# A stage of its own for the rotated attention of an eight-step transformer kernel

**Profile.** The page is one execution under the profiler, slowest core; times in us unless marked ns, Lnnn a source line. Parts: engine busy times, 40 slices in busy tenths (PEclk is TensorE's granted clock), DMA queues, the critical chain, the costliest instruction groups (busy, mean ns, idle before and its releaser), DMA issues. The chain is left out here.

```text
span 2535.5 us, 34388 instructions
## 1 busy us (share of the span) xinstructions
PE 2397.6 (95%) x11680; PEld 1923.6 (76%) x11680; DVE 1142.2 (45%) x1942; ACT 911.6 (36%) x2388; POOL 873.4 (34%) x660
## 2 busy tenths in 40 slices
PE   7999999999999979998999998979999999997999
PEld 5888888888888868886777776657777777776787
DVE  6322323232222344435443444566766567666322
ACT  5533344343334321114444543534433344333000
POOL 3323131331313067752322321134544345333441
PEclk9999999999999989998999999989999999999999
DMA  4111020210201032301100001121101111001111
GB/s 145 54 35 57 14 70 12 58 46 25 62 8 54 0 121 94 99 33 38 29 12 22 21 4 44 69 61 38 34 24 33 37 37 33 25 21 30 50 46 41
DMA packets 56961, 110.09 MB, mean 43 GB/s; under 512 B 7632, under 2 KB 12240, under 8 KB 56784
## 3 DMA queue, kind: packets, MB, share of 16 engines
q1 hardware_dynamic: 51440, 93.96, 12.6%
q0 software_dynamic: 3024, 11.01, 1.2%
q10 hardware_dynamic: 2448, 4.52, 0.5%
HBM read 107.37 MB, written 2.10 MB: 43 GB/s over the span
## 5 line engine op out<-in xcount | busy, mean ns | idle before, releaser
L64 PE MATMUL ps<-l_wo_hi,l_heads_hi 128*128 128x512 f32 (+1 forms) x640 | 260.0, 406 | 26.6 <-DVE all_x L800 16.7
L64 PE MATMUL ps<-all_xn_hi,l_wq_hi 128*128 128x512 f32 (+1 forms) x640 | 258.5, 404 | 0.0
L67 PE MATMUL ps<-all_xn_hi,l_wq_lo 128*128 128x512 f32 (+1 forms) x640 | 252.3, 394 | 0.0
L68 PE MATMUL ps<-all_xn_lo,l_wq_hi 128*128 128x512 f32 (+1 forms) x640 | 252.2, 394 | 0.0
L68 PE MATMUL ps<-l_wo_lo,l_heads_hi 128*128 128x512 f32 (+1 forms) x640 | 250.4, 391 | 0.0
L67 PE MATMUL ps<-l_wo_hi,l_heads_lo 128*128 128x512 f32 (+1 forms) x640 | 250.1, 391 | 0.0
L462 POOL TENSOR_TENSOR l_probs<-l_probs,l_recip 128x512 f32<-128x512 f32 (+1 forms) x96 | 127.3, 1326 | 313.4 <-DVE l_recip L778 313.4
L1281 POOL TENSOR_TENSOR l_probs<-l_probs,l_recip 128x512 f32<-128x512 f32 x64 | 66.7, 1042 | 483.2 <-DVE l_recip L1563 483.0
L64 PEld LDWEIGHTS ps<-l_wo_hi,l_heads_hi 128*128 128x128 f32 (+1 forms) x640 | 120.2, 188 | 66.4 <-issue 29.0
L64 PE MATMUL ps<-all_ctx_hi,l_wk_hi 128*128 128x512 f32 (+1 forms) x352 | 145.3, 413 | 8.3 <-POOL l_wk_lo L445 8.3
L1553 DVE TENSOR_TENSOR l_probs<-ps,l_bias 128x512 f32<-128x512 f32 x64 | 44.2, 691 | 219.3 <-PE ps L1353 219.2
(11 more groups left out here) (270 smaller groups left out, 5789.9 us busy)
## 6 DMA issues: line engine op xcount, KB each, us to landing
l_stage<-in_l_wq SPq DMA_DIRECT2D x64, 256.0 KB, 2.6
l_stage<-in_l_wo SPq DMA_DIRECT2D x64, 256.0 KB, 2.6
glu_scales<-in_glu_scale SPq DMA_DIRECT2D x21, 512.0 KB, 4.1
glu_stage<-in_glu_w POOLq DMA_DIRECT2D x21, 512.0 KB, 5.0
l_stage<-in_l_wv SPq DMA_DIRECT2D x40, 256.0 KB, 2.6
l_stage<-in_l_wk SPq DMA_DIRECT2D x40, 256.0 KB, 2.6
moe_stage<-in_experts SPq DMA_DIRECT2D x32, 256.0 KB, 2.6
l_stage<-in_l_wq SPq DMA_DIRECT2D x16, 192.0 KB, 2.4
```

What stands on the lines that cost most here:

```text
L64: ins = nc.tensor.matmul(out, wh, xh, start=first, stop=False)
L67: nc.tensor.matmul(out, wl, xh, start=False, stop=False)
L68: return nc.tensor.matmul(out, wh, xl, start=False, stop=last)
```

**Starting point.**

- median of three runs: 2537.45 us (2536.03 to 2539.08)
- the profiled execution's own time: 2537.16 us
- its span in the trace: 2535.5 us
- TensorE busy: 2397.6 us (95%)
- VectorE, ScalarE, GpSimd busy: 45%, 36%, 34%
- first and last start of the rotation's crossed part (L712): 1693.8 and 2291.2 us
- last addition of the output to the tokens (L800) starts at: 2328.3 us

**Computes.**

```python
q = _rope((query @ wq).reshape(bs, s, 32, 128).transpose(0, 2, 1, 3))   # query = layernorm(x)
k = _rope((key @ wk).reshape(bs, s, 8, 128).transpose(0, 2, 1, 3))      # key = value = ctx_4096
v = (value @ wv).reshape(bs, s, 8, 128).transpose(0, 2, 1, 3)
scores = jnp.einsum('bhgqd,bhkd->bhgqk', q.reshape(bs, 8, 4, s, 128), k) / jnp.sqrt(jnp.float32(128))
masked = jnp.where(mask[:, None, None].astype(bool), scores, -1000000000.0)
w = jax.nn.softmax(masked, axis=-1)
out = jnp.einsum('bhgqk,bhkd->bhgqd', w, v)
x = x + out.transpose(...).reshape(bs, s, 32 * 128) @ wo
```

**Change tried.** The third attention leaves the shared `attention_phase` for a function of its own. Its first group has its own order of steps, in which the norm is woven: M are the scales of the norm, X a tile (normed by ScalarE alone, turned by TensorE into the two output banks, split), Y a piece of the first weights, G the mask. Keys and values are loaded first and their high halves come from ScalarE. T and A share two banks in turn, the output has two. The groups behind the first have a new order. Waits of TensorE for a bank go by the operation that read it, not by a count that VectorE raises later. The scale of the scores is multiplied into a second pair of rotation tables for the queries, and no longer applied in the exponential and to the maximum. The text of the first group stands outside of the loop on every engine.

```diff
-L3 = Attention(
-    "l3", groups=8, dh=128, shared_kv=True, on_latents=False, scale=float(1 / np.sqrt(np.float32(128))),
-    bias=False, mask="float", rope=True,
-    order="aK0 aHK0 aQ0 W0 aHQ0 aQ1 aHQ1 aQ2 aV0 aHQ2 aS0 aE0 aQ3 aHQ3 aS1 aU0 aN0 aS2 aE1 W1 bV0 aN1 aS3 aT0 "
-          "aE2 aN2 bK0 aE3 aN3 aT1 bHK0 bQ0 W2 aT2 bHQ0 bQ1 aT3 bHQ1 bQ2 aA0 W3 bHQ2 bQ3 bS0 aA1 bS1 bE0 aO0 "
-          "bHQ3 bN0 aA2 bS2 W4 bE1 aO1 bN1 aA3 bT0 W5 bS3 bE2 bN2 bT1 bE3 bN3 aO2 bT2 W6 bU0 W7 bT3 aO3 bA0 "
-          "bA1 W8 bO0 bA2 bO1 bA3 bO2 bO3 W9")
...
+LAST_FIRST_GROUP = (
+    "aM0 Y0 aX0 Y1 Y2 aX1 aK0 Y3 Y4 aX2 aX3 aV0 bX0 aU0 Y5 bV0 aG0 bK0 aQ0 aQ1 bX1 aS0 aQ2 bX2 aS1 bU0 bX3 aQ3 aE0 "
+    "aN0 aE1 aE2 W0 aS2 aN1 bQ0 aN2 aS3 bQ1 aT0 bQ2 W1 bS0 aN3 aT1 aE3 aT2 bQ3 aT3 W2 bS1 aA0 W3 bS2 aA1 bE0 bE1 "
+    "bS3 bN0 aA2 aO0 aO1 bE2 aA3 bE3 bN1 bN2 bN3 bT0 aO2 W4 bT1 bT2 bT3 aO3 bA0 bA1 bO0 bA2 W5 W6 bA3 bO1 W7 bO2 W8 "
+    "bO3 W9 ")
+LAST_GROUPS = (
+    "aK0 aQ0 aQ1 aQ2 aS0 aV0 aE0 aS1 aU0 aQ3 aN0 aE1 W0 aN1 aS2 bV0 W1 aS3 aE2 aN2 aT0 aN3 bQ0 aE3 W2 aT1 bK0 W3 "
+    "aT2 aT3 bQ1 aA0 bU0 bS0 aA1 bE0 bQ2 bS1 aO0 bE1 bN0 bN1 bS2 bQ3 W4 aA2 aO1 bE2 aA3 bS3 bT0 bN2 bN3 bT1 aO2 bE3 "
+    "bT2 bT3 W5 aO3 bA0 bA1 W6 bA2 bO0 bO1 bA3 W7 bO2 W8 bO3 W9 ")
+
+
+def last_attention_phase(nc, G, d):
...
+    NJ, NG, dh = 4, 8, P
+    FIRST, REST = in_steps(LAST_FIRST_GROUP), in_steps(LAST_GROUPS)
+    KINDS, TURNED = ("K", "Q"), ("K", "V", "U", "Q")
+    HEADS = 2 * NJ
+    ROTATED = HEADS + 2
+    STAGES, NW, NY = 5, 10, 6
+    PROJ, SCORE, TURN, OUT = 0, 2, 4, 6
+    P_RING, H_RING = 4, 2
+    SCALE = float(1 / np.sqrt(np.float32(dh)))
...
+        def turn_bank(steps, step):
+            return TURN + count(steps, "TA", step) % 2
...
+        def norm_slot(tile):
+            return probs[:, tile % P_RING, :]
...
+        def each_group(eng, group):
+            group(0, FIRST, True)
+            with eng.Fori(1, NG - 1) as g:
+                group(g, REST, True)
+            group(NG - 1, REST, False)
...
+            def low_half(n, place):
+                _, hi, lo = piece(n)
+                pool.wait_ge(w_hi, place + 1)
+                nc.gpsimd.tensor_tensor(lo, stage[:, (NY + n) % STAGES, :], hi.bitcast(F32), ALU.subtract).then_inc(w_ready, 1)
+                pool.wait_ge(w_ready, place + 1)
+                pool.sem_inc(stage_free, 1)
...
+            def bank_turned(g, steps, step):
+
+                uses = [s for s in steps if s[1] in "TA"]
+                at = uses.index(step)
+                if at < 2 and steps is FIRST:
+                    return
+                half, kind, n = uses[at - 2]
+                before = 0 if at >= 2 else 1
+                if kind == "T":
+                    pe.wait_ge(turned_out, (g - before) * HEADS + head_no(half, n) + 1)
+                else:
+                    pe.wait_ge(heads_out, (g - before) * B + batch_no(half, n) + 1)
+
...
+                        if at_start and kind == "Q" and n == 0:
+                            pe.wait_ge(xn_out, HB * (half + 1))
+                        job(g, steps, half, kind, n)
+                    elif kind == "X":
+                        pe.wait_ge(h_ready, m + 1)
+                        if m >= 2:
+                            pe.wait_ge(xn_out, m - 2 + 1)
+                        for c in range(C):
+                            col = slice(c * P, (c + 1) * P)
+                            last = nc.tensor.transpose(G.ps[:, OUT + m % 2, col], norm_slot(m)[:, col], G.ident[:])
+                        last.then_inc(xn_turned, 1)
+                    elif kind == "S":
+                        made = max(rotated_no(steps, (half, "Q", n)), rotated_no(steps, (half, "K", 0)))
+                        pe.wait_ge(rotated_out, g * ROTATED + made + 1 + 2)
+                        pe.wait_ge(score_free, g * HEADS + i + 1)
+                        for b in range(HB):
+                            col = slice(b * P, (b + 1) * P)
+                            last = nc.tensor.matmul(G.ps[:, SCORE + i % 2, col], q[:, n, col], k[:, half, col],
+                                                    start=True, stop=True)
...
+                        bank_turned(g, steps, (half, kind, n))
+                        pe.wait_ge(probs_ready, g * HEADS + i + 1)
...
+                    elif kind == "O":
+                        if m == 0:
+                            pe.wait_ge(w_ready, g * NW + NY + NJ)
+                            if at_start:
+                                pe.wait_ge(xn_out, B)
+                        pe.wait_ge(heads_out, g * B + m + 1)
+                        pe.wait_ge(added, g * B + m + 1)
+                        for j in range(NJ):
+                            last = product(nc, G.ps[:, OUT + m % 2, :],
+                                           at(heads, ALL, m % H_RING, slice(j * P, (j + 1) * P)),
+                                           at(wo, ALL, j), j == 0, j == NJ - 1)
+                        last.then_inc(projected, 1)
...
+            def high_half(n, place):
+                a.wait_ge(staged[(NY + n) % STAGES], place)
+                nc.scalar.copy(piece(n)[1], stage[:, (NY + n) % STAGES, :]).then_inc(w_hi, 1)
+
+            def normed(tile):
+                nc.scalar.activation(norm_slot(tile), G.x[:, tile, :], ACT.Identity, bias=shift[:, tile:tile + 1],
+                                     scale=rstd[:, tile:tile + 1]).then_inc(h_ready, 1)
...
+                        normed(0)
+                    elif kind == "X":
+                        if m + 1 < B:
+                            if m + 1 >= P_RING:
+                                a.wait_ge(xn_turned, m + 1 - P_RING + 1)
+                            normed(m + 1)
+                        a.wait_ge(xn_turned, m + 1)
+                        nc.scalar.copy(G.xn[0][:, :, m * P:(m + 1) * P],
...
+                            pj = probs[:, i % P_RING, b * P:(b + 1) * P]
+                            last = nc.scalar.activation(pj, pj, ACT.Exp, bias=neg_max[:, n, b:b + 1],
+                                                        accum_out=sums[:, n, b:b + 1])
...
+                by_cos, by_sin = (q_cos, q_sin) if kind == "Q" else (cos, sin)
+                if steps is FIRST and m == 0:
+                    dve.wait_ge(table_in, 32)
+                    nc.vector.tensor_scalar(q_cos[:], cos[:], SCALE, None, ALU.mult).then_inc(scaled, 1)
+                    nc.vector.tensor_scalar(q_sin[:], sin[:], SCALE, None, ALU.mult).then_inc(scaled, 1)
+                if steps is FIRST and kind == "Q" and n == 0:
+                    dve.wait_ge(scaled, 2)
+                nc.vector.tensor_tensor(straight[:, m % 2, :].rearrange(by_tok, b=HB), src.rearrange(by_tok, b=HB),
+                                        by_cos[:].unsqueeze(1).to_broadcast([P, HB, P]), ALU.mult)
+                for to, of in ((0, rows), (rows, 0)):
+                    last = nc.vector.tensor_tensor(
+                        crossed[to:to + rows, m % 2, :].rearrange(by_tok, b=HB), src[of:of + rows, :].rearrange(by_tok, b=HB),
+                        by_sin[of:of + rows, :].unsqueeze(1).to_broadcast([rows, HB, P]), ALU.mult)
+                last.then_inc(crossing, 1)
...
+                        nc.vector.tensor_reduce(neg_max[:, n, :], pj, AX.X, ALU.max, negate=True).then_inc(max_ready, 1)
...
-    lambda nc, G, d, out: attention_phase(nc, G, d, L3),
+    lambda nc, G, d, out: last_attention_phase(nc, G, d),
```

More of the change, by code:

```diff
@@ L1894, in _, with count, job_no, rotated_no @@
                     tile_stats(nc, G, n)
+LAST_FIRST_GROUP = (
[4 rows of a table added]
+LAST_GROUPS = (
[3 rows of a table added]
+def last_attention_phase(nc, G, d):
[8 more added lines that the diff above has]
+    SCALE = float(1 / np.sqrt(np.float32(dh)))
+    with ExitStack() as ctx:
+        t = Tiles(nc, ctx, "l3")
+        wq, wk, wv = t.pair("wq", [P, C, NJ * dh]), t.pair("wk", [P, C, dh]), t.pair("wv", [P, C, dh])
+        wo = t.pair("wo", [dh, NJ, D])
+        stage = t.sb("stage", [P, STAGES, D])
+        q, k = t.sb("q", [dh, NJ, HALF]), t.sb("k", [dh, 2, HALF])
+        straight, crossed = t.sb("straight", [P, 2, HALF]), t.sb("crossed", [P, 2, HALF])
+        valuesT, v = t.sb("valuesT", [dh, HALF]), t.pair("v", [P, 2, HB * dh])
+        probs = t.sb("probs", [P, P_RING, HB * P])
+        probsT = t.pair("probsT", [P, NJ, HB * P])
+        heads = t.pair("heads", [dh, H_RING, NJ * P])
+        neg_max, sums, recip = (t.sb(n, [P, NJ, HB]) for n in ("neg_max", "sums", "recip"))
+        cos, sin, q_cos, q_sin = (t.sb(n, [P, P]) for n in ("cos", "sin", "q_cos", "q_sin"))
+        mask_add = t.sb("mask_add", [P, B, P], BF16)
+        mean_var = t.sb("ln_mean_var", [P, B, 2])
+        var_eps, root, rstd, shift = (t.sb("ln_" + n, [P, B]) for n in ("var_eps", "root", "rstd", "shift"))
+        mask_raw = t.sb("mask_raw", [P, B * P])[:]
+        staged = [t.sem(f"staged{s}") for s in range(STAGES)]
```

(304 more changed lines are left out.)

**Forecast.** TensorE was taken to set the pace, stopping for buffers and order. Eight groups at 5 us (40 us) and 6 us from the opening gave 2537 - 46 = 2491 us; the forecast was 2492 us, between 2476 and 2512.

**After the run.** New time over old: 0.9843, so faster.

| | before | after |
|---|---|---|
| median | 2537.24 us (2536.03 to 2539.08, 4 runs) | 2497.64 us (2495.69 to 2499.24, 4 runs) |
| ratio | | 0.9843 (0.9826 to 0.9860) |
| span in the trace | 2535.5 us | 2497.6 us |
| first key product of the attention starts at | 1688.31 us | 1678.69 us |
| first key product of its second group | 1769.75 us | 1761.80 us |

The kernel is 39.6 us faster. The last row is the distance between first key products of one group and the next: (2214.99 - 1761.80) / 6 after, (2248.35 - 1769.75) / 6 before.

A forecast was written before the change was run, and what follows sets the result against it.

The forecast's parts named there:

- banks and order together give 5 us in each of eight groups: Rotated attention's groups: shared and doubled banks plus a new order remove two thirds of 7.5 us a group, 40 us altogether.
- estimated floor of 72: TensorE in one attention group: products, scores and transposes alone need some 72 us of nearly 80, by the author's estimate.
- the 7.5 us: Each attention group: TensorE time above its estimated need, of which two thirds, 5 us, were expected to go.
- the scale, moved into the tables, adds nothing but slack, as VectorE isn't the limit: Attention heads: dropping a small VectorE operation from each by scaling the tables gains no time, only slack.
- 6 us from the opening: First group: 36 key and value products, 8 us, move under the norm; queries start little earlier; 6 us counted.
- one wait stays at the group's end, at the third head product, whose bank the first has just left: End of an attention group: TensorE still waits there for that bank; no size was given.
- The strongest way against it: New order only trades waits and unrolled first group stalls TensorE on instructions: ends at 2545 us; chance of slower 0.03.
- The sum of 46 us: Whole kernel: 40 us from the eight groups and 6 us from the opening, taken off 2537 us.

**Why the prediction was nearly right, and where it wasn't.**

**The main cause: banks.** The change makes the kernel 39.6 us faster (2537.24 to 2497.64 us), and what carries most of it is that turned probabilities and the output no longer have a single PSUM bank each. With the banks of before, and the order of before in all groups but the first, the new stage took 2531.38 us; the added banks alone, the order still that one, brought it to 2497.20 us. Per group that is 78.07 us against 75.36 us. In the trace TensorE's 16.1 us of waits for the split of the turned probabilities and 13.2 us for the addition of the output shrank to 0.7 us and to none. How much of it is the second bank for turning and how much the second one for the output was not run.

The group's 4.24 us (79.77 to 75.53 us), step by step. The last column is what TensorE waits in a group for the split of the turned probabilities and for the addition of the output (the sum over six groups, divided by six):

| what is added | us a group | step | those waits, us a group |
|---|---|---|---|
| kernel before | 79.77 | | 3.6 |
| the stage in its new function, with banks, order and scale of before | 78.61 | -1.16 | 3.0 |
| scale in the rotation tables | 78.07 | -0.54 | 2.8 |
| two shared banks for transposes and heads, two for the output | 75.36 | -2.71 | none |
| new order of the groups | 75.53 | +0.17 | none |

The steps hold in this order; another order could share them out otherwise. What the banks give is what was left of these waits, and the two steps above them shorten the same waits.

**Step: banks and order together give 5 us in each of eight groups.** The mechanism was right for the banks, the size too large, and half of the named cause, the order, did nothing. Banks and order gave 2.5 us in a group of the loop. I took two thirds of everything between the group's 80 us and an estimated floor of 72, though the waits that the profile listed for the two single banks came to 3.7 us a group (29.3 us in eight). With these waits gone a group still takes 75.5 us, 3.5 us above that floor. If the floor is right, nearly half of the 7.5 us never was the banks'; 0.6 us of it came as a wait for GpSimd's normalisation. The new order was credited too: with the banks of before it took 2585.98 us, 49 more than the kernel before, as it sets transposes and outputs side by side; with the added banks the old order took 2497.20 us and the new one 2497.64 us.

**Step: the scale, moved into the tables, adds nothing but slack, as VectorE isn't the limit.** Wrong. With the scale back in the exponential and on the maximum the changed kernel took 2503.63 us, 6.0 us more, and a group 0.5 us more. VectorE is busy for 52 of a group's 80 us and far from the limit, but it is the engine that frees what TensorE waits for, and one in-order queue: every operation ahead of a low half or an addition delays it. With the scale back, 0.3 us of the 0.5 us are a set of transposes that waits for such a low half.

**What the prediction left out.** The listing of the change had it: TensorE now waits directly for the operation that reads a projection bank, where VectorE used to wait for its own rotation or split and then raise a count. The timeline of VectorE before, at the end of two rotations:

```profile
1957.92 1.39 DVE L712 TENSOR_TENSOR l_crossed<-ps,l_sin 64x512 f32<-64x512 f32 x2
1959.47 0.18 DVE L778 RECIPROCAL l_recip<-l_sums 128x4 f32<-128x4 f32 x1 [0.15 <-DVE l_crossed L712]
...
1971.73 1.39 DVE L712 TENSOR_TENSOR l_crossed<-ps,l_sin 64x512 f32<-64x512 f32 x2
1973.42 0.69 DVE L764 TENSOR_TENSOR l_probs<-ps,l_mask_add 128x512 f32<-128x512 f32 x1 [0.29 <-PE ps L535]
```

and in the new stage with banks and order of before:

```profile
1960.31 1.39 DVE L2264 TENSOR_TENSOR l_crossed<-ps,l_sin 64x512 f32<-64x512 f32 x2
1961.73 0.18 DVE L2307 RECIPROCAL l_recip<-l_sums 128x4 f32<-128x4 f32 x1
...
1973.61 1.39 DVE L2264 TENSOR_TENSOR l_crossed<-ps,l_q_sin 64x512 f32<-64x512 f32 x2
1975.03 0.69 DVE L2300 TENSOR_TENSOR l_probs<-ps,l_mask_add 128x512 f32<-128x512 f32 x1
```

The next operation follows the rotation after 0.03 us instead of 0.15 us (four of a group's ten rotations) or 0.30 us (two of them); behind the other four VectorE waits longer for TensorE in both kernels. The row with 0.29 us names a set of scores, but the set that it needs started at 1970.74 us and takes 0.81 us. With 0.24 us behind one split of the values that is 1.3 us of VectorE's time in a group. And nearly all of the 1.16 us arise where TensorE waits for what VectorE's queue makes: laid side by side, a group of the kernel before falls behind one of the new function by 0.8 us at sets of transposes, behind reciprocals and low halves, and by 0.3 us at output products, behind the addition. So this wait is the likeliest owner of the 1.16 us. It is argued from these lines; a kernel that differs in this wait alone wasn't run, and the new function also keeps its keys and values in other shapes.

**Step: 6 us from the opening.** Keys and values of the first group were to run under the norm. Right in its mechanism: the first product started 9.6 us earlier, the first query product 1.1 us later. With keys and values put behind the norm again the kernel took 2506.81 us, 9.2 us more, so the weave was worth 3 us more than forecast. That does not add to the gain in full, as without it opening and first group are not shorter than before, added banks or not: counted from the last product of the stage before, the second group's first key product starts after 100.9 us in the kernel before, 101.3 us without the weave and 92.2 us in the changed kernel. From that product on, the two traces share out 38.6 us like this: 8.6 us up to the second group (6 and 5 were forecast), 25.4 us in the six groups behind it (30 forecast), 4.5 us in the last one and what follows (5 forecast).

**Step: one wait stays at the group's end, at the third head product, whose bank the first has just left.** Right: 0.7 us in seven of the eight groups. But it is no wait that was left over at this product. In the kernel before, and in the first group of the changed one, the first output product waits those 0.7 us for the same low half, so the new order moved the wait and the total stayed at 5.8 us.

**The strongest way against it** was that the new order only trades waits and the unrolled first group stalls. It did trade a little, 5.7 us of waits for GpSimd, of which 1.6 us in the first group; a stall for instructions shows nowhere in the first group's timeline. The sum of 46 us was 6 us too high. That it came so near is in part luck: in a group of the loop banks and order gave 2.5 us of the 5 that they were to give, and the scale and the rest of the new function, for which the sum had nothing, put 1.7 us beside them.

**What to carry to other kernels.**

Before crediting a new order, find where the bottleneck engine waits for a single buffer and ask whether a second one alone removes it; here it did, and an order tuned for two buffers was the worse choice with one (2585.98 us against 2531.38 us). An engine at 65% that frees the bottleneck's buffers is on the path: its small operations and its waits for itself count for every buffer behind them in its queue. Let the consumer wait for the reading operation itself instead of for a count that the reader raises afterwards: that the 1.16 us a group come from this is likely, but no run isolates it.

**What the runs showed of the hardware.**

A stop of about 2 us can cost more than itself. In the kernel with the new order and the banks of before, the stretches around one such stop (us, then busy us of TensorE, weight loads, VectorE, ScalarE, GpSimd, then the granted clock):

```profile
1984.00:1987.60 3.60, 1.26 (x9) 0.81 (x9) 3.05 (x5) 0.58 (x1) 3.23 (x3) 1.00 0.10 15
1987.60:1991.40 3.80, 3.80 (x13) 2.97 (x12) 0.69 (x1) 0.58 (x1) 1.41 (x2) 0.55 0.41 124
1992.00:2000.00 8.00, 8.00 (x46) 6.84 (x46) 7.33 (x12) 3.31 (x11) 1.30 (x1) 1.00 0.00 0
```

and its product after the stop, beside the whole group of the kernel before:

```profile
1987.62 0.59 PE L64 MATMUL ps<-all_xn_hi,l_wq_hi 128*128 128x512 f32 x1
```

```profile
1849.50:1929.30 79.80, 75.20 (x370) 60.47 (x369) 51.77 (x88) 30.68 (x95) 33.94 (x28) 1.00 0.11 33
```
